# Adding the experts' weighted rows into the output by accumulating scatters, and deeper token and slice passes

## The chip, the cores and the metric

One core of a Trainium2 chip runs the whole program. The metric is the device time of one execution in microseconds (us), as the median of several runs. The engines are TensorE (PE, with its weight loads PEld), VectorE (DVE), ScalarE (ACT), GpSimd (POOL) and SyncE (SP). Each has its own instruction stream; they meet at semaphores.

## The reference, cut to what matters

There are 6250 nodes with 256 features, 200,000 edges sorted by target, and 8 edge types. Two layers follow each other; each has a graph part, a mixing part and a feed-forward part. The second layer's graph part sums neighbours' rows, and its feed-forward part is a mixture of 8 experts, of which each token takes the best two:

```python
def _moe(tokens, router_w, w1, b1, w2, b2):
    probs = jax.nn.softmax(tokens @ router_w.T, axis=-1)
    rw, re = jax.lax.top_k(probs, 2)
    rw = rw / jnp.maximum(rw.sum(-1, keepdims=True), 1e-12)
    combine = zeros((N, E)).at[arange(N)[:, None], re].set(rw)
    out = tokens
    for e in range(E):
        h = gelu(tokens @ w1[e] + b1[e], approximate=False)
        out = out + combine[:, e:e + 1] * (h @ w2[e] + b2[e])
    return out
```

In the kernel `tokens` are the normalised rows, and their sum with the residual is the array to which the experts' rows are added. The first layer's feed-forward part is an attention over 8 heads of 64 slices: every token gets softmax weights over the slices, and the slices' sums of tokens are accumulated over all tokens.

## The kernel before, in words

The nodes lie in 49 tiles of 128 rows (the last has 106). `acc` holds the running result of all tiles in SBUF. The program is a row of stages; after each, all engines meet (`phase_end`). Within a stage every engine walks over the same steps and waits for counts that other engines raise (`wait_ge(*upto(name, count))`). The stages, with their stretch of the span: edge tables (to 107 us), first norm and relation products (to 612), first gather (to 2609), slice pass and slice attention (to 2983), second norm (to 3153), second gather (to 5175), token pass (to 5408), experts and combine (to the end).

**Slice pass** (`f1_` steps; DVE L1544 to L1577, PE L2126 to L2150, ACT L1035 to L1052, POOL L873 to L876). `staged` yields three offsets: in one step DVE takes the softmax maximum of tile u-2, normalises tile u-1 into one of two buffers `a_xn` (L1561), adds and takes statistics of tile u, then finishes the softmax of tile u-2. PE transposes tile u-1, makes its logits (L2137), then transposes the softmax weights of tile u-2 (L2145) and adds weights times rows into four banks (L2148). DVE's normalisation waits until the previous tile's L2148 has read `a_xn` (`f1_u_mm`). POOL raises the variance to the power -1/2 (L876).

**Second gather** (`g1_` steps). 391 groups of four indirect DMAs, each of 128 rows of `z_table`, are issued by POOL (`gather_rows`, L667) into a ring of eight slots. Per group and target tile (440 pairs) DVE makes a one-hot of 128 x 512 (`targets1`, `one_hots`, L1313), two groups ahead; PE multiplies it with the gathered rows (L2007); DVE adds the sum to `acc` (L1389). The loops run over four pairs a turn and load four table entries each turn (`windows`). Beside it, for 49 turns, keys and values of a linear attention are made; ACT has squares, a copy and a root there (L1092 to L1109), and nothing after that.

**Token pass** (`c_` steps). `stepped` yields three offsets. ACT scales the tile (L1125); DVE takes its statistics (L1809 to L1813); POOL the power (L903); DVE normalises into `x4` (L1804), adds into `acc` (L1806); PE transposes (L1889), ACT copies (L1121), PE multiplies by the router (L2311), DVE copies the logits (L1816) in the same step. Every seven tiles (`RB`), `route` picks two experts for the batch in seven parts spread over the next steps, with small chained DVE operations: each token gets a position within each chosen expert's region, counted on PE (`ranks`). POOL scatters each tile of `x4` twice, once per choice, into `xn_by_expert` (L896), twelve tiles behind. At the end, tables are made that say for each of 105 expert tiles which expert it belongs to (`tile_exp`) and where its rows lie (`tile_row`).

**Experts.** 105 tiles of 128 rows, in order of their expert; seven loop turns of 15 (`SPB`); every engine loads its table entries at the head of a turn (`windows`). SP loads the tile (L805) as soon as the tile three before has been transposed; PE transposes it, DVE copies it (L1866), PE makes the hidden rows of the tile before (L2334) and the outputs of the tile before that (L2343), ACT copies the weights and applies the activation (L1150, L1140), DVE adds the bias (L1848), POOL stores the tile in order into `y_by_expert` (L917).

**Combine.** After the last store, POOL gathers for each token tile the two expert rows (L926), six tiles ahead; DVE multiplies them by the weights `cw` and adds them to `acc` (L1878); SP stores `acc` to `out` (L809).

Of the kernel before, what the change touches and what calls it, by code (L numbers as in the profile page):

```python
# [17 lines left out]
FP32 = mybir.dt.float32  # L18
BF16 = mybir.dt.bfloat16
I32 = mybir.dt.int32  # L20
# [35 lines left out]
RB = 7  # L56
NBT = NT // RB
XR = 3 * RB
CAPT = -(-N // P) + 1
NST = (2 * N + NE * (P - 1)) // P  # L60
SPB = 15
SPARE = NST - -(-2 * N // P)
REG = NE * CAPT + SPARE
OR = 6


def build(nc, x, src, dst, etype, gnn0_w, gnn0_root, gnn0_bias, mix_wqkv, mix_wq_t, mix_wproj, mix_bproj,
# [5 lines left out]
    with ctx:  # L73
# [58 lines left out]
        for lane, first, count_, then_ in (  # L132
                ("early_0", "ct_oh", 2 * NT * CPT, "s_t_mm"), ("early_1", "ct_mm", NT * CPT, "s_xt"), ("early_2", "g0_toh", NPR + 3, "s_h_mm"),
                ("early_3", "g0_look_mm", NPR + 2, "s_h"), ("early_4", "g0_wsel", NPR + 1, "s_y_mm"), ("early_5", "g0_wgt", NPR + 1, "s_y"),
                ("early_6", "edges_in", 48, "s_out"), ("early_7", "w0_in", 16 * 9, "w_moe_in"), ("early_8", "gate_w", 4, "o_1"),
                ("early_9", "gate_w_mm", 2, "o_2"), ("early_a", "gate_b", 1, "r_sel"), ("early_b", "kmax", 1, "r_pos"),
# [30 lines left out]
        xs_d = dram("xn_4_by_expert", (REG * P, C))  # L167
        ys_d = dram("y_by_expert", (NST * P, C))

# [30 lines left out]
        zero_row = sb("zero_row", [1, NE], I32)  # L200
# [111 lines left out]
        oh = [ar.take(GRP * P).rearrange("p (j n) -> p j n", j=GRP) for _ in range(4)]  # L312
        woh = [ar.take(GRP * P).rearrange("p (j n) -> p j n", j=GRP) for _ in range(2)]
# [78 lines left out]
        a_xn = [ar.take(C + 1) for _ in range(2)]  # L392
# [38 lines left out]
        ra = [ar.take(RB * 8).rearrange("p (t e) -> p t e", e=8) for _ in range(3)]  # L431
        rb = [ar.take(RB) for _ in range(6)]
        desc8 = ar.take(8)
        base8 = ar.take(8)
# [5 lines left out]
        r_past = ar.take(NST * 8, FP32, 1).rearrange("p (i e) -> p i e", e=8)  # L440
        r_row = ar.take(NST, FP32, 1)
        r_exp8 = ar.take(64).rearrange("p (e j) -> p e j", j=8)
        cw = ar.take(NT * 2).rearrange("p (t k) -> p t k", k=2)
        posf = ar.take(NT * 2).rearrange("p (t k) -> p t k", k=2)
        pos = ar.take(NT * 2, I32).rearrange("p (t k) -> p t k", k=2)
        posy = ar.take(NT * 2, I32).rearrange("p (t k) -> p t k", k=2)
        r_off = ar.take(8)
        r_way = ar.take(NT * 8).rearrange("p (t e) -> p t e", e=8)
        r_ways = ar.take(NT)
# [31 lines left out]
        zero_t = ar.take(C)  # L481
        x4_at = ar.at
        x4 = [ar.take(C) for _ in range(XR)]
        ar = Arena(x4_at)
        o_y = [[ar.take(C) for _ in range(2)] for _ in range(OR)]
        s_x = [ar.take(C) for _ in range(3)]
        s_y = [ar.take(C) for _ in range(3)]
        ar = Arena(after_c)
# [1910 lines left out]
```

## Time and profile before

| | us |
|---|---|
| median of 3 runs | 5775.29 (5770.7 to 5775.91) |
| the profiled execution, its own time | 5788.08 |
| its span, first to last instruction | 5786.4 |
| PE busy | 4094.0 (71%) |
| POOL busy | 3445.6 (60%) |
| DVE busy | 2891.5 (50%) |
| ACT busy | 731.5 (13%) |

The mean granted clock of TensorE was 0.87 of its full speed. A share of busy time is an average over stages with different bounds, so a stage is read by itself: which engine is full in it, and which wait ends last. "Idle before, releaser" in a group of instructions is the time that the engine stood still just before them, with what ended it. PEq, POOLq and so on are an engine's sequencer. Matmul records can overlap, since they are pipelined.

### The profile page before, as it was taken

Reading aid. Unit: us, or ns where it says so; the run is one execution under the profiler, and the core shown is the slowest. Engines: PE = TensorE matmul, PEld = TensorE weight load, DVE = VectorE, ACT = ScalarE, POOL = GpSimd, SP = SyncE. Lnnn points to the kernel's source line nnn. Section 1 sums busy time; section 2 is a strip of 40 time slices with the busy share of each in tenths; the row PEclk is TensorE's granted clock in tenths of the full one; section 3 lists DMA queues with packets and bytes.
Section 4 is the critical chain, followed back from the end, with each engine's and each line's share of the span. In section 5 each row is a group of like instructions: output and inputs, shape, how many; then the busy total and the mean of one; then the engine's idle time right before and its main releaser. Section 6 shows DMA issues by size and latency. Waiting matters only on the chain.

```text
span 5786.4 us, 91330 instructions
## 1 busy us (share of the span) xinstructions
PE 4094.0 (71%) x18466; PEld 2917.2 (50%) x18469; DVE 2891.5 (50%) x8771; ACT 731.5 (13%) x1512; POOL 3445.6 (60%) x3700
## 2 busy tenths in 40 slices
PE   4999677777777777766888667777666666664590
PEld 3555455566555555553456444545444444443580
DVE  6888555555656566656754333333322222236333
ACT  0222111111100000001223000110000000002350
POOL 0111577777777777770002777777777777756326
PEclk8999888988989999978989999899878888775795
DMA  2333444444555555541124333333333333331334
GB/s 84 127 127 132 131 138 139 142 139 143 144 154 161 159 157 163 157 133 63 63 78 155 109 109 109 110 111 111 110 110 110 110 109 110 104 117 62 102 118 138
DMA packets 389679, 701.56 MB, mean 121 GB/s; under 512 B 96061, under 2 KB 259741, under 8 KB 382629
## 3 DMA queue, kind: packets, MB, share of 16 engines
q0 software_dynamic: 165360, 449.59, 26.4%
q10 hardware_dynamic: 135244, 125.67, 7.3%
q1 hardware_dynamic: 89000, 125.45, 6.5%
q8 instruction: 30, 0.49, 0.0%
q14 instruction: 45, 0.36, 0.0%
HBM read 571.07 MB, written 127.70 MB: 121 GB/s over the span
## 4 chain that ended last, share of the span: by engine, by line
POOL 44%; issue 24%; PE 20%; DVE 5%; DMA 4%; ACT 1%; POOLq 1%; SPq 1%; ACTq 0%; DVEq 0%
POOL arena L667 43%; PE bank L1973 6%; DMA arena<-y_table,arena 2%; PE bank L1889 2%; PE bank L2334 2%; PE bank L2199 2%; PE bank L2343 2%; PE bank L2148 1%; PE bank L1956 1%; POOL arena L926 1%; PE bank L1988 1%; PE bank L2311 1%; PE bank L2211 1%; DVE arena L1577 1%; DVE arena L1570 1%
## 5 line engine op out<-in xcount | busy, mean ns | idle before, releaser
L2007 PE MATMUL bank<-arena 128*128 x7040 | 2074.7, 448 | 1123.6 <-SPq L506 925.3
L2007 PEld LDWEIGHTS bank<-arena 128*128 128x128 f32 x7040 | 1499.6, 222 | 1577.2 <-issue 1351.3
L667 POOL DMA_INDIRECT arena<-z_table,arena x1564 | 1526.7, 976 | 493.0 <-issue 474.4
L667 POOL DMA_INDIRECT arena<-y_table,arena x1564 | 1497.4, 957 | 486.2 <-issue 463.7
L1389 DVE TENSOR_TENSOR acc<-acc,bank 128x256 f32 x880 | 367.0, 417 | 1030.7 <-PE bank L2007 1024.5
L1313 DVE TENSOR_TENSOR arena<-iota,dl_t 128x512 bf16<-128x512 f32 (+1 forms) x883 | 606.6, 687 | 133.8 <-issue 98.7
L1433 DVE TENSOR_SCALAR arena<-iota,dl_t,arena 128x128 f32<-128x128 f32 x1764 | 501.1, 361 | 61.0 <-DVE arena L1428 33.1
L1973 PE MATMUL bank<-arena 128*128 128x512 f32 x784 | 354.7, 606 | 7.9 <-issue 7.7
L855 POOL TENSOR_TENSOR arena<-arena,mhalf 128x1 f32<-128x1 f32 x49 | 50.2, 1025 | 509.6 <-DVE arena L1309 509.6
L1404 DVE TENSOR_SCALAR arena<-arena,node_at 128x512 bf16<-128x512 uint16 x443 | 167.7, 378 | 299.0 <-DMA arena<-dst_rows 288.1
L1889 PE MATMUL bank<-ident,arena 128*128 128x128 f32 x700 | 156.5, 309 | 183.8 <-DVE arena L1804 77.1
L1973 PEld LDWEIGHTS bank<-arena 128*128 128x128 f32 x784 | 146.9, 192 | 177.6 <-issue 177.6
L1313 DVE TENSOR_TENSOR arena<-iota,typ_t 128x32 bf16<-128x32 f32 x884 | 174.5, 197 | 106.4 <-issue 98.8
L1889 PEld LDWEIGHTS bank<-ident,arena 128*128 128x128 f32 x700 | 91.8, 152 | 252.0 <-issue 82.8
L876 POOL TENSOR_TENSOR arena<-arena,mhalf 128x1 f32<-128x1 f32 x49 | 27.0, 551 | 297.5 <-DVE arena L1309 297.5
L1419 DVE TENSOR_TENSOR arena<-arena,bank 128x96 f32<-128x96 bf16 x441 | 108.8, 247 | 190.6 <-PE bank L2016 133.9
L2016 PEld LDWEIGHTS bank<-rc,arena 128*128 128x128 bf16 x1768 | 111.3, 102 | 167.0 <-issue 118.1
L917 POOL DMA_DIRECT2D y_by_expert<-arena x105 | 57.0, 543 | 198.8 <-DVE arena L1848 192.2
L944 ACT ACTIVATE arena<-bank 128x512 f32<-128x512 f32 x196 | 117.3, 598 | 367.5 <-PE bank L1973 367.5
L2016 PE MATMUL bank<-rc,arena 128*128 x1768 | 115.9, 177 | 66.8 <-DVE arena L1419 50.0
L1125 ACT ACTIVATE arena<-acc,rdeg 128x256 f32<-128x256 f32 x49 | 24.3, 498 | 1067.0 <-DVEq L548 1067.0
L883 POOL TENSOR_TENSOR arena<-arena,mhalf 128x1 f32<-128x1 f32 x49 | 27.0, 550 | 185.1 <-DVE arena L1309 185.1
(389 smaller groups left out, 4933.3 us busy)
## 6 DMA issues: line engine op xcount, KB each, us to landing
arena<-dst_rows ACTq DMA_DIRECT2D x444, 128.0 KB
y_table<-arena SPq DMA_DIRECT2D x49, 1024.0 KB, 4.3
arena<-xn_t ACTq DMA_DIRECT2D x196, 128.0 KB
arena<-y_table,arena POOLq DMA_INDIRECT x1564
arena<-z_table,arena POOLq DMA_INDIRECT x1564
arena<-xn_by_expert SPq DMA_DIRECT2D x105, 128.0 KB, 2.1
y_by_expert<-arena POOLq DMA_DIRECT2D x105, 128.0 KB, 2.0
xn_t<-arena ACTq DMA_DIRECT2D x98, 128.0 KB, 2.5
```

The costliest lines, as they stand in the source:

```text
L667: pool.indirect_dma_start(out=ring[:, at_:at_ + C], out_offset=None, in_=table, in_offset=bass.IndirectOffsetOnAxis(ap=idx_s[:, k:k + 1], ...
L944: act.activation(ysb[s_][:, 512 * b_:512 * b_ + 512], bank[b_][:, :], ACT.Copy).then_inc(sem("n0_y_act"), 1)
L1313: return dve.tensor_tensor(v, iota[:, 0:wide].unsqueeze(1).broadcast_to([P, GRP, wide]), span(values, g * GRP, GRP).unsqueeze(2).broadcast ...
L1389: dve.tensor_tensor(at(acc, w), at(acc, w), bank[h % 2][:, 0:C], ALU.add).then_inc(sem(pre + "_add"), 1)
L1404: dve.tensor_scalar(oht[h], drow[h], col(node_at, g), None, ALU.is_equal).then_inc(sem("g0_oh"), 1)
L1433: dve.tensor_scalar(woh[b_][:, j, :], iota[:, :], span(dl_t, g * GRP + j, 1), wgt[b_][:, j:j + 1], ALU.is_equal, ALU.mult).then_inc(sem("g ...
L1889: last = pe.transpose(dst_[:, P * k:P * k + P], src_[:, P * k:P * k + P], ident[:, :])
L1973: last = mm(bank[b_][:, :], xnt[s_][:, P * k:P * k + P], w_all[:, k, 512 * b_:512 * b_ + 512], start=k == 0, stop=k == KC - 1)
L2007: last = mm(bank[h % 2][:, 0:C], lhs[:, j, :], rows_, start=j == 0, stop=j == GRP - 1)
L2016: last = mm(bank[7][:, 3 * R * j:3 * R * (j + 1)], oht[h][:, P * j:P * j + P], at(rc3, w), start=True, stop=True)
L2199: last = mm(bank[s][:, 0:C], k_swt[t % 4][:, P * j:P * j + P], f_m[:, j, :], start=False, stop=j == 3)
L2334: last = mm(bank[2 + h % 3][:, P * f:P * f + P], lhs, s_xt[h % 3][:, P * k:P * k + P], start=k == 0, stop=k == KC - 1)
```

## The change

**Slice pass:** `deep` yields four offsets, unrolled; `a_xn` has four buffers; DVE normalises first in its step; PE's weight transposes and sums belong to the tile three steps back, and its transposes of the new tile stand between them.

**Second gather:** the one-hots are made by ACT, as `Relu(1 - (target - column)^2)`, in two buffers of squares; DVE no longer makes them.

**Token pass:** also `deep`; the router product belongs to the tile three steps back. Batches have five tiles (ten batches). The rows in `x4` and `xn_by_expert` are 260 words wide: behind the 256 features stand the token's number, the code of its first expert and two numbers for the weights. Counting starts anew at tile 25, so that each half of the tokens has its own expert regions and its own tables; the first half's tables are made within the loop. SP stores each tile of `acc` to `out` in this pass.

**Experts:** 57 tiles for each half, 114 in all, which alternate between the halves; 19 loop turns of 6. DVE adds the bias into `s_t`, multiplies by the row's weight into `s_y`, and `weigh` takes token numbers and weights out of the loaded rows with three operations of one column. SP's load of a tile waits also for `weigh` of the tile three before. POOL adds the tile's rows into `out` by an accumulating indirect DMA; it waits until the scatter two tiles before has landed. Rows of padding carry a token number past the end and are left out by the bounds check. The combine is gone.

```diff
-RB = 7
-NST = (2 * N + NE * (P - 1)) // P
-SPB = 15
-OR = 6
+RB = 5
+XR = 4 * RB
+XW = C + 4
+HT = 25
+NSH = (2 * HT * P + NE * (P - 1)) // P
+NST = 2 * NSH
+SPB = 6
...
+        def deep():
+            none = (None, None, None)
+            for u in range(NT + 3):
+                yield [(u - k, (u - k) % 2, (u - k) // 2) if 0 <= u - k < NT else none for k in range(4)]
...
@@ SP, token pass
+            for t in range(NT):
+                if t == HT + RB:
+                    zero_rest(0)
+                sp.wait_ge(*upto("c_x34", t + 1))
+                r = rows_of(t)
+                sp.dma_start(out[t * P:t * P + r, :], acc[0:r, t, :]).then_inc(sem("s_out"), 16)
...
@@ SP, experts
                     if due(q - 2):
                         sp.wait_ge(*upto("s_t_mm", q - 2))
                         alone(sp)
+                        sp.wait_ge(*upto("s_wt", 3 * (q - 2)))
+                        alone(sp)
                     sp.dma_start(s_x[h % 3], xs_d[bass.ds(at_[h] * P, P), :]).then_inc(sem(f"s_in{h % 3}"), 16)
-            for t in range(NT):
-                sp.wait_ge(*upto("o_2", t + 1))
...
@@ POOL, experts
-                    pool.dma_start(rows(ys_d, i * SPB + h), s_y[h % 3]).then_inc(sem(f"s_yout{h % 3}"), 16)
+                    if due(q - 1):
+                        earlier = (h + 1) % 3
+                        pool.wait_ge(*upto(f"s_yout{earlier}", 16 * ((q - 2 - earlier) // 3 + 1)))
+                        alone(pool)
+                    pool.indirect_dma_start(
+                        out=out[:, :], out_offset=bass.IndirectOffsetOnAxis(ap=s_tok[h][:, 0:1], axis=0),
+                        in_=s_y[h % 3], in_offset=None, bounds_check=N - 1, oob_is_err=False,
+                        compute_op=ALU.add).then_inc(sem(f"s_yout{h % 3}"), 16)
...
-            for t in range(NT):
-                r = rows_of(t)
-                if due(t - OR + 1):
-                    pool.wait_ge(*upto("o_2", t - OR + 1))
-                for k in range(2):
-                    pool.indirect_dma_start(
-                        out=o_y[t % OR][k][0:r, :], out_offset=None, in_=ys_d[:, :],
...
@@ ACT, second gather
+            def targets1(g, h):
+                sq = off_sq[h % 2]
+                if due(g - 1):
+                    act.wait_ge(*upto("g1_oh", g - 1))
+                for j in range(GRP):
+                    act.activation(sq[:, j, :], iota[:, :], ACT.Square, scale=-1.0, bias=span(dl_t, g * GRP + j, 1)).then_inc(sem("g1_sq"), 1)
+                act.wait_ge(*upto("g1_sq", GRP * (g + 1)))
+                if due(g - 3):
+                    act.wait_ge(*upto("g1_sum_mm", g - 3))
+                act.activation(oh[h], sq, ACT.Relu, scale=-1.0, bias=ones[:, 0:1]).then_inc(sem("g1_oh"), 1)
...
             for i, m1, m2 in gather_bodies(act):
                 for h in range(BPB):
+                    targets1(i * BPB + h + 2, (h + 2) % BPB)
...
@@ DVE, slice pass
+            for (t, s, n), (tb, sb_, nb), (t_, s_, n_), _ in deep():
+                if tb is not None:
+                    dve.wait_ge(*upto("f1_rstd", tb + 1))
+                    if due(tb - 3):
+                        dve.wait_ge(*upto("f1_t", tb - 3))
+                        dve.wait_ge(*upto("f1_u_mm", tb - 3))
+                    dve.tensor_scalar(a_xn[tb % 4][:, 0:C], acc[:, tb, :], a_mv[sb_][:, 0:1], a_rstd[sb_], ALU.subtract, ALU.mult).then_inc(sem("f1_xn"), 1)
...
@@ DVE, second gather
-                    targets1(g + 2, (h + 2) % BPB)
...
@@ DVE, experts
             def expert_out(q, h, ex):
                 dve.wait_ge(*upto("s_y_mm", q + 1))
+                dve.tensor_tensor(s_t[h % 3], bank[5 + h % 3][:, 0:C], b2_b[:, bass.ds(ex, 1), :].rearrange("p a n -> p (a n)"), ALU.add).then_inc(sem("s_t"), 1)
+                dve.wait_ge(*upto("s_t", q + 1))
...
+                dve.tensor_scalar(s_y[h % 3], s_t[h % 3], s_wt[h % SPB][:, 1:2], None, ALU.mult).then_inc(sem("s_y"), 1)
+
+            def weigh(q, h):
+                row = s_x[h % 3]
+                dve.scalar_tensor_tensor(s_wt[h][:, 0:1], row[:, C + 1:C + 2], col(code, q), row[:, C + 2:C + 3], ALU.is_equal, ALU.mult).then_inc(sem("s_wt"), 1)
+                dve.tensor_copy(s_tok[h], row.bitcast(I32)[:, C:C + 1]).then_inc(sem("s_wt"), 1)
+                dve.wait_ge(*upto("s_wt", 3 * q + 2))
+                dve.tensor_tensor(s_wt[h][:, 1:2], s_wt[h][:, 0:1], row[:, C + 3:C + 4], ALU.add).then_inc(sem("s_wt"), 1)
...
                     if due(q - 1):
-                        expert_out(q - 2, (h + 1) % 3, ex[h])
+                        expert_out(q - 2, (h + SPB - 2) % SPB, ex[h])
+                    weigh(q, h)
-            for t in range(NT):
-                dve.wait_ge(*upto(f"o_in{t % OR}", 32 * (t // OR + 1)))
...
@@ PE, token pass
+            for _, _, (t_, s_, n_), (td, sd, nd) in deep():
+                if td is not None:
+                    pe.wait_ge(*upto("c_x4t", td + 1))
...
+                if t_ is not None:
+                    pe.wait_ge(*upto("c_xn", t_ + 1))
```

## Rows read from the trace of the kernel before

**Rows 1.** The page's chain that ended last, shares by engine.

```profile
POOL 44%; issue 24%; PE 20%; DVE 5%; DMA 4%; ACT 1%; POOLq 1%; SPq 1%; ACTq 0%; DVEq 0%
```

**Rows 2.** Stretches: us; PE, PEld, DVE, ACT, POOL busy (instructions); PE clock; DMA share; GB/s.

```profile
2665.00:2940.00 275.00, 227.21 (x843) 123.80 (x843) 194.45 (x441) 66.58 (x134) 24.22 (x44) 1.00 0.18 63
...
4170.00:5160.00 990.00, 639.45 (x2066) 456.38 (x2067) 264.13 (x503) 0.00 (x0) 755.54 (x770) 0.82 0.37 109
5178.00:5355.00 177.00, 81.86 (x329) 58.70 (x329) 114.03 (x467) 38.85 (x101) 97.78 (x118) 0.50 0.24 85
...
5408.00:5650.00 242.00, 219.08 (x1470) 198.39 (x1470) 83.14 (x218) 122.13 (x316) 56.53 (x105) 0.95 0.35 113
5650.00:5786.00 136.00, 0.00 (x0) 0.00 (x0) 47.50 (x98) 0.00 (x0) 94.89 (x99) 0.51 0.47 143
```

**Rows 3.** Second gather's indirect DMAs: busy, mean ns; then min/median/max ns early on.

```profile
L667 POOL DMA_INDIRECT arena<-z_table,arena x1564 | 1526.7, 976 | 493.0 <-issue 474.4
...
L667 POOL DMA_INDIRECT arena<-z_table,arena x186: 945/949/1408, 3163.3 to 3399.9; - x186
```

**Rows 4.** Second gather's timeline: start, duration, of POOL and VectorE about one long DMA.

```profile
4715.04 0.95 POOL L667 DMA_INDIRECT arena<-z_table,arena  x1 [0.30 <-SPq L506]
4715.28 0.69 DVE L1313 TENSOR_TENSOR arena<-iota,dl_t 128x512 f32<-128x512 f32 x1 [1.20 <-issue]
...
4717.39 0.69 DVE L1313 TENSOR_TENSOR arena<-iota,dl_t 128x512 f32<-128x512 f32 x1
4717.55 1.34 POOL L667 DMA_INDIRECT arena<-z_table,arena  x1 [0.30 <-issue]
```

**Rows 5.** ScalarE's activations of 128 columns, group by line.

```profile
L1140 ACT ACTIVATE arena<-bank,arena 128x128 f32<-128x128 f32 x210 | 65.9, 364 | 92.5 <-PE bank L2334 92.4
```

**Rows 6.** Slice pass: VectorE's normalisation, mean ns and what it waits for.

```profile
L1561 DVE TENSOR_SCALAR arena<-acc,arena 128x256 f32 x44 | 18.3, 415 | 52.8 <-PE bank L2148 52.8
```

**Rows 7.** Token pass: chain, from a plain step over one batch of seven.

```profile
5248.50 1.03 PE bank L2311 x4
5251.27 1.03 PE bank L2311 x4
...
5275.61 1.03 PE bank L2311 x4
```

**Rows 8.** Token pass: POOL's step on the timeline, VectorE's wait for the router.

```profile
5251.66 0.57 POOL L903 TENSOR_TENSOR arena<-arena,mhalf 128x1 f32<-128x1 f32 x1
...
5254.75 0.57 POOL L903 TENSOR_TENSOR arena<-arena,mhalf 128x1 f32<-128x1 f32 x1
...
L1816 DVE COPY arena<-bank 128x8 f32<-128x8 f32 x49 | 8.2, 167 | 53.4 <-PE bank L2311 53.4
```

**Rows 9.** Chain at the end of the token pass.

```profile
5400.20 8.07 POOLq L548
```

**Rows 10.** Expert loop: the chain over one turn of 15 tiles.

```profile
5442.77 2.94 issue
...
5447.10 1.67 PE bank L2343 x4
...
5451.60 0.22 PE bank L1889 x2
...
5453.58 0.22 PE bank L1889 x2
...
5477.31 2.87 issue
```

**Rows 11.** Second gather: VectorE's one-hots and the idle time before them.

```profile
L1313 DVE TENSOR_TENSOR arena<-iota,dl_t 128x512 f32<-128x512 f32 x440 | 303.3, 690 | 122.3 <-issue 98.7 <-PE bank L2007 16.5 <-DVE acc L1719 7.1
```

**Rows 12.** DMA issues: KB each, median us from issue to landing.

```profile
arena<-xn_by_expert SPq DMA_DIRECT2D x105, 128.0 KB, 2.1
...
xn_by_expert<-arena POOLq DMA_INDIRECT x98, 2.5
arena<-y_by_expert,arena POOLq DMA_INDIRECT x98, 2.8
```

More of the change, by code:

```diff
@@ L391, in build @@
         a_xin = [ar.take(C) for _ in range(2)]
-        a_xn = [ar.take(C + 1) for _ in range(2)]
+        a_xn = [ar.take(C + 1) for _ in range(4)]
         a_xnt = [ar.take(C) for _ in range(2)]
@@ L1743, in _ @@
             chain(dve.tensor_scalar(desc8, iota[:, 0:8], -1.0, 8.0, ALU.mult, ALU.add))
[L1744 removed]
+            for half in range(2):
+                chain(dve.tensor_scalar(base8[:, 8 * half:8 * half + 8], iota[:, 0:8], float(CAPT * P), float(half * RH * P), ALU.mult, ALU.add))
             row8 = iota[:, 0:8]
@@ L1798, in _ @@
+            for (t, s, n), (tb, sb_, nb), (t_, s_, n_), (td, sd, nd) in deep():
                 if t_ is not None:
@@ L1837, in _ @@
-            chain(dve.tensor_scalar(tile_exp[:, 2:2 + NST], r_row, float(NE - 1), None, ALU.min))
-            chain(dve.tensor_tensor(r_past, r_past, eachi(r_jump), ALU.mult))
-            chain(dve.tensor_reduce(r_row, r_past, AX, ALU.add))
-            dve.tensor_tensor(tile_row[:, :], r_row, iota[0:1, 0:NST], ALU.add).then_inc(sem("r_tiles"), 1)
+                if td is not None:
+                    dve.wait_ge(*upto("c_r_mm", td + 1))
+                    dve.tensor_copy(at(logits, td), bank[3][:, 0:8]).then_inc(sem("c_r"), 1)
+                    for b_ in range(NBT):
+                        after = td - min(RB * b_ + RB, NT) + 1
+                        for part in ((0,), (1, 2, 3), (4, 5), (6,))[after] if 0 <= after < 4 else ():
+                            route(b_, part)
+                    if td == HT + RB - 2:
+                        tables(0)
@@ L1841, in _ @@
+            for part in range(1, 7):
+                route(NBT - 1, part)
+            tables(1)
+            dve.wait_ge(*upto("r_code_mm", 1))
+            dve.tensor_copy(code, bank[6][:, 0:NST]).then_inc(sem("r_code"), 1)
+            dve.wait_ge(*upto("r_code", 1))
             if phase_end(dve):
@@ L2130, in _ @@
                         pe.wait_ge(*upto("f1_xnt", t))
-                    transposes(bank[0], a_xn[s]).then_inc(sem("f1_t"), 1)
+                    transposes(bank[0], a_xn[t % 4]).then_inc(sem("f1_t"), 1)
+                if t_ is not None:
+                    r = rows_of(t_)
+                    for j in range(4):
+                        last = mm(bank[4 + j][:, 0:257], a_sw[s_][0:r, P * j:P * j + P], a_xn[t_ % 4][0:r, :],
+                                  start=t_ == 0, stop=is_last(t_), skip_group_check=True)
+                    last.then_inc(sem("f1_u_mm"), 1)
+                if t is not None:
                     if due(t - 1):
```

320 lines of the change are left out of this document (158 added, 162 removed).

## The prediction

> **What bounds the kernel now.** I read the granted clock of the core first (0.87 on average), then the chain of waits by engine, then busy time by stage, and inside each stage that the diff touches the timeline and the groups by line. The chain is a sum of stages with different bounds: GpSimd (POOL) holds 44% of it and TensorE (PE) 20% [rows 1]. In the second gather (3156 to 5176) POOL issues one indirect DMA after another, 770 in 990 us, while PE, VectorE (DVE) and ScalarE (ACT) all have room and ACT, in its second half, has nothing to do [rows 2]. In the slice pass (its steady part is the row from 2665) PE is busy 227 of 275 us and DVE 194: neither is full, each waits for the other once a tile. In the token pass (5178 to 5355) PE is at half clock and nothing is full: DVE's chain of small operations and POOL's scatters alternate. The expert loop (5408 to 5650) is PE's. The combine at the end has no PE work: POOL gathers, DVE adds, 136 us [rows 2].
>
> **Second gather: DVE's one-hots go to ACT.** The name of the change does not say it, but the diff takes `one_hots` out of DVE here. The gathers' shortest and middle durations are 945 and 949 ns, their mean 976 [rows 3]. The long ones begin while a DVE one-hot (L1313) runs and last until it ends and then the usual time: the one at 4717.55 begins 0.16 us into a one-hot of 0.69 and takes 1.34; the one at 4715.04, into which a one-hot begins later, takes 0.95 [rows 4]. The excess is 1564 x (976 - 949) = 42 us, all on POOL, which sets the end here. I take L1313 as the only cause. Removing L1313 gives 41 us. ACT pays per group four Squares of 128 columns and one Relu of 512: 4 x 0.36 by its nearest activations [rows 5] and for the Relu at most the same, 2.9 us, against 4 x 1.25 = 5.0 us of gathers per group; even with its 2 us of key work per four groups it stays ahead, and it works two groups ahead of PE. Ends: 30 (other stalls appear) to 43.
>
> **Slice pass, four deep.** A tile takes 275/44 = 6.25 us; in it PE is busy 227/44 = 5.2 and DVE 194/44 = 4.4 [rows 2]. The order of before makes DVE's normalisation wait for PE's last product of the previous tile: 52.8 us over 44 tiles [rows 6], and PE's next transposes wait for that normalisation. With four buffers of `a_xn` and PE working one step later, this ring is cut: PE's step and DVE's step (4.4 busy, about 4.8 with gaps) each depend on the other's previous step, so a step is the longer one, about 5.4 us with a gap. 49 x (6.25 - 5.4) = 42, less one more step of filling: 40 us. Ends: 25 and 50 (PE without a gap). POOL's power, one per tile, is covered.
>
> **Token pass, four deep, batches of five.** A plain step is 2.77 us and a batch of seven takes 27.1, so routing adds 27.1 - 7 x 2.77 = 7.7 us per batch of DVE's time [rows 7]. The DVE wait for the router product (L1816, 53.4 us, 1.09 per tile) goes [rows 8]. But what is late next is POOL's power: its result is needed at the start of DVE's next step, so a plain step falls only to about 2.4. Routing is now paid per five tiles and has four more small operations: 8.3/5 = 1.66 a tile instead of 1.10. POOL needs 3.1 us per tile (one power, two scatters) [rows 8] and pushes back in the short steps. Stepping through five tiles gives 19.3 us, 3.86 a tile, against 27.1/7 = 3.87: nothing won. The first half's tables (some 17 operations, 5 us) move into the loop. On the other side fewer scatters are left at the end, 16 instead of 24, 1.27 us each: about 10 us. The slow end after the last scatter, with POOL's 8.07 us, stays [rows 9]. Sum: 5 us won. Ends: 25 won, 15 lost. SP's 49 stores of `out` move here from the end; SP otherwise waits here, and the DMA engines are a quarter busy [rows 2].
>
> **Experts and combine.** Removed: the combine, from 5650 on, and DVE's position arithmetic. Added: nine tiles (114 for 105), 19 loop turns for 7, per tile a multiplication by the weight and three tiny operations on DVE, and an accumulating scatter instead of a plain store. A tile now costs PE 1.98 us, and a loop turn 2.9 us of idleness plus 1.9 for tiles that run slower behind it (a second product of 1.67 us is one): 34.5 - 15 x 1.98 = 4.8 [rows 10]. The idle time is the loading of table entries: DVE's 110 turns with four entries in the gather cost 98.7/110 = 0.9 us each [rows 11], PE's with 15 here 2.9; with six I take 1.4, and half of that slowness, 0.9: 2.3. Per tile, SP's load now also waits for DVE's `weigh` of the tile three back, which stands behind two operations of the size of [rows 6], 0.42 us; from the start of a step to the end of `weigh` I count 1.5 us, then 2.1 of load [rows 12] and 0.5 of signals, 4.1 in all, for which there are two steps: 2.1 a tile rather than 1.98. DVE's own work (three operations of 0.42, three of 0.17 [rows 6, 8], 1.8 with the gaps) fits in that. PE side: 19 x (6 x 2.1 + 2.3) = 283. ACT's work is unchanged.
>
> The scatter is the unknown: POOL issues tile q only when q-2 has landed, so a tile takes at least (L + 0.3)/2, L being issue to landing. No accumulating DMA is in this trace. From below: a plain scatter, 2.5 us. From above: a gather and then a scatter, 2.8 + 2.5 = 5.3 [rows 12]. I take 4.4, the two less one issue of 0.95, since it reads and writes but is issued once. That gives 2.35 a tile, 268 in all, under PE's 283. The page DMA: Bandwidth & Descriptors of the Trainium skill (section on the anatomy of one DMA) puts a DMA at 2.0 us plus bytes over 436 GB/s. That would be about 2.6 us for twice the bytes, an estimate from the page: by it the pair of scatters never binds and the sum is the same, by the 5.3 of the rows it is 40 us worse. The trace's 2.5 for one copy is near the page; no run here shows an accumulation. The same page (how a descriptor splits) says that pieces not aligned to 256 bytes cost additional transactions, which speaks against the widened rows of 1040 bytes. The trace has only rows of 1024 there, and a price from it is not to be had.
>
> With 4 us of head and 6 of tail (last product, scaling, scatter) the stage takes 293 against 5786.4 - 5408.3 = 378 now [rows 9]: 85 us won. Ends: PE at 1.98 with turns of 1.2: 19 x 13.1 + 10 = 259, 119 won; L = 5.3 and turns on top: 19 x (6 x 2.8 + 2.3) + 10 = 373, 5 won.
>
> **Sum.** 41 + 40 + 5 + 85 = 171 us. The profiled execution took 5788.1 us, 1.7 more than its span and 12.8 above the median of the runs (5775.3). 5788.1 - 171 = 5617 in its terms, 5604 in the median's: I say 5605. All good ends: 237 won, 5538. All bad ends: 45 won, 5730.
>
> **Rivals.**
> (a) The accumulation costs as much as a gather and a scatter, L = 5.3 or a little more. For it: the transfer must read and then write the same row. Then POOL's wait sets the tile at 2.8, the stage takes 330 to 373, and the total is 5640 to 5685. It shows as POOL waiting for a landing while PE waits for DVE. 20%.
> (b) Loop turns cost what they cost today, 4.8 each, since the clock falls at each: 19 x (6 x 2.1 + 4.8) + 10 = 341, so 5653. For it: slow tiles behind a stop [rows 10]. Against it: half as long a stop. 13%.
> (c) Slower than before: the rows of one accumulating scatter are not overlapped. 128 rows over 16 engines are 8 each; if each needs the whole time that a scatter takes without its issue, 2.5 - 0.95 [rows 4, 12], L is 8 x 1.55 + 0.95 = 13.4 us. Then a tile takes 6.85, the stage 791, and the total is 5775 - 86 + 413 = 6102. It decides from L = 7.9 on (114 x 4.1 + 10 = 477 eats the other 86 us and 0.2%). Against it: plain scatters of 128 rows land in 2.5 [rows 12], so plain rows do overlap. 7%.
> (d) The one-hots don't free POOL, or ACT's waits for PE's key products make PE late: then 41 us stay, and the total is 5645. Against it: rows 4 are clear, and ACT has 2 us of room a group. 5%.
>
> **How the numbers follow.** The forecast (5545 to 5640) has 55%; (a) 20, (b) 13, (d) 5, (c) 7. The range takes in (a), (b) and (d), and below nearly all the good ends of the terms: 5545 to 5695. A measurement of this kernel can tell about 0.2%, 12 us, from no change. Everything but (c) is faster by more than that, even with all bad ends together; only an L just short of (c)'s point would come out the same: faster 0.91, same 0.02, slower 0.07.
>
> **What would show it.** Right: gathers of the second stage at a mean near 950 ns and that stage about 40 us shorter; the slice pass at 5.4 us a tile with PE's idle time gone; the token pass within 15 us of today; no gathers after the last expert tile, and some 15 us per turn of the expert loop. Wrong: POOL's idle time in the expert loop ended by a DMA landing, and turns of 17 us or more (a, or c if far more); PE's half clock in each turn (b); second-stage gathers still above 970 ns (d).

## The result and the profile after

The changed kernel takes 5555.3 us (median of four runs, 5550.7 to 5559.0) where the kernel before, run beside it, takes 5775.6: a ratio of 0.962, 95% interval 0.9603 to 0.9636, or 220 us less. The forecast was 5605 with a range of 5545 to 5695. The profiled execution after took 5559.0 with a span of 5557.2, so the two spans differ by 229.2.

The span splits at three instants: the first and the last gather from `z_table`, and the end of the token pass, which is the end of GpSimd's 8.07 us in [rows 9]. The gathers' groups of the kernel before and of the one after give the first two (shortest, middle and longest duration in ns, then first and last start):

```profile
L667 POOL DMA_INDIRECT arena<-z_table,arena x1564: 943/949/1477, 3163.3 to 5165.6; - x196
```

```profile
L679 POOL DMA_INDIRECT arena<-z_table,arena x1564: 942/946/1144, 3084.2 to 5038.4; - x196
```

The chain of waits at the end of the token pass after gives the third (start, length, what):

```profile
5256.85 8.08 POOLq L554
```

| stretch | before | after | less | forecast |
|---|---|---|---|---|
| start to first `z_table` gather (holds the slice pass) | 3163.3 | 3084.2 | 79.1 | 40 |
| first to last `z_table` gather | 2002.3 | 1954.2 | 48.1 | 41 |
| last gather to the end of the token pass | 242.7 | 226.5 | 16.2 | 5 |
| experts (and combine) to the end | 378.1 | 292.3 | 85.9 | 85 |

The four terms add up to the 229. The slice pass gave nearly twice its term; the experts gave theirs. One trace of each kernel fixes a stretch only to some 10 us: in the other traces with the same work there, the first stretch reads 3150 to 3160 before and 3076 to 3089 after, the second 1996 to 2000 before and 1954 to 1960 after. So part of the 48 belongs to the execution of the kernel before that was profiled; by these traces the second gather is some 44 us shorter.

The steady stretches after (us; PE, PEld, DVE, ACT, POOL busy; PE clock; DMA share; GB/s), to be held against [rows 2], show it:

```profile
2665.00:2855.00 190.00, 190.00 (x781) 115.65 (x780) 175.64 (x412) 61.56 (x123) 22.53 (x42) 1.00 0.25 85
4100.00:5030.00 930.00, 605.87 (x1993) 433.90 (x1992) 114.97 (x266) 423.60 (x1109) 703.39 (x745) 0.84 0.39 112
5058.00:5218.00 160.00, 75.45 (x315) 57.80 (x315) 126.97 (x565) 37.20 (x100) 101.67 (x120) 0.50 0.41 138
5265.00:5540.00 275.00, 241.74 (x1555) 200.91 (x1555) 176.08 (x664) 129.68 (x336) 167.64 (x109) 0.99 0.62 101
```

In the slice pass TensorE is now busy in every microsecond, at full clock as before. In the second gather ScalarE is busy where it had nothing to do, and VectorE is busy for 12% of the time instead of 27%. The token pass is still at half clock (0.50).

**Slice pass.** In the kernel before TensorE waits three times a tile. Its groups of instructions by line, 2665 to 2940, 44 tiles (busy, mean ns, idle before and what ended it):

```profile
L2137 PE MATMUL bank<-arena 128*128 128x512 f32 x177 | 88.0, 619 | 8.7 <-ACT arena L1040 8.7
...
L2145 PE MATMUL bank<-ident,arena 128*128 128x128 f32 x176 | 28.9, 287 | 11.6 <-DVE arena L1577 11.6
L1889 PE MATMUL bank<-ident,arena 128*128 128x128 f32 x90 | 19.6, 300 | 27.5 <-DVE arena L1561 27.5
```

The wait for the normalisation (L1561) is 27.5 us of these 47.8; the others are for ScalarE's copy (8.7) and for the softmax weights (L1577, 11.6). After, 2665 to 2855, 41 tiles, against these lines and [rows 6]:

```profile
L2211 PE MATMUL bank<-arena 128*128 128x512 f32 x166 | 82.4, 618 | 0.0
L2202 PE MATMUL bank<-arena 128*128 128x257 f32 x328 | 77.9, 380 | 0.0
...
L2192 PE MATMUL bank<-ident,arena 128*128 128x128 f32 x164 | 24.7, 273 | 0.0
...
L1593 DVE TENSOR_SCALAR arena<-acc,arena 128x256 f32<-128x256 f32 x41 | 16.8, 409 | 0.0
L1949 PE MATMUL bank<-ident,arena 128*128 128x128 f32 x82 | 15.7, 273 | 0.0
```

VectorE's normalisation (L1593) no longer waits at all, and no product of TensorE does. A tile takes 190/41 = 4.63 us. TensorE's timeline (start, length) shows how products follow each other:

```profile
2701.25 1.98 PE L2211 MATMUL bank<-arena 128*128 128x512 f32 x4
2703.07 0.60 PE L2192 MATMUL bank<-ident,arena 128*128 128x128 f32 x4
2703.50 0.38 PE L1949 MATMUL bank<-ident,arena 128*128 128x128 f32 x2
2703.72 1.90 PE L2202 MATMUL bank<-arena 128*128 128x257 f32 x8
```

The four logit products end at 2701.25 + 1.98 = 2703.23, and the next transposes have begun at 2703.07: 0.16 us of the tail of one group lies under the start of the next.

**Second gather.** The gathers and ScalarE's one-hots, over the whole stage, against [rows 3]:

```profile
L679 POOL DMA_INDIRECT arena<-z_table,arena x1564 | 1479.0, 946 | 492.3 <-issue 471.2 <-DMA arena<-idx_t 16.2 <-SPq L512 4.9
...
L1117 ACT ACTIVATE arena<-iota,dl_t 128x128 f32<-128x128 f32 x1768 | 558.6, 387 | 276.3 <-PE bank L2329 274.1 <-SPq L554 2.2
L1121 ACT ACTIVATE arena<-arena,ones 128x512 f32<-128x512 f32 x442 | 318.9, 722 | 308.5 <-PE bank L2067 271.1
```

**Token pass.** The powers of the 49 tiles, before and after, give the length of the loop:

```profile
L903 POOL TENSOR_TENSOR arena<-arena,mhalf x49: 550/568/576, 5178.0 to 5356.9; 128x1 f32<-128x1 f32 x49
```

```profile
L929 POOL TENSOR_TENSOR arena<-arena,mhalf x49: 548/566/614, 5051.3 to 5220.3; 128x1 f32<-128x1 f32 x49
```

That is 178.9/48 = 3.73 us a tile before and 169.0/48 = 3.52 after. From the last power to the end it was 51.4 and is 44.6.

**Experts.** The chain over one turn of six tiles, to be held against [rows 10]:

```profile
5340.61 1.41 DVEq L577
...
5342.80 1.15 PE bank L2402 x8
...
5346.71 2.50 DMA arena<-xn_by_expert
...
5356.88 1.15 PE bank L2402 x8
```

VectorE's loading of table entries (DVEq L577) stands ahead of its copy at each turn's head, and TensorE's products (L2402, the head of the next turn 14.1 us later) behind that; within the turn the chain goes through SyncE's load of the rows. Over 5285 to 5530 the scatters and TensorE's transposes read:

```profile
L948 POOL DMA_INDIRECT out_x<-arena x101 | 156.3, 1548 | 90.2 <-DMA out_x<-arena 41.2 <-issue 26.8 <-DVE arena L1914 22.2
...
L1949 PE MATMUL bank<-ident,arena 128*128 128x128 f32 x202 | 41.6, 287 | 14.7 <-DMA arena<-xn_by_expert 7.9 <-issue 3.8 <-DVE arena L1932 1.6
```

101 scatters in 245 us are 2.43 us a tile, 14.6 a turn. An accumulating scatter holds GpSimd for 1.55 us, and 41 of the 90 us of its idle time end with a landing: the scatters take part in pacing the loop.

### The profile page after: what moved, and what is told of

It is laid out like the page before. It is cut to its first block and busy times, and to the rows that moved or that the text cites. A ratio compares the mean times of both kernels' runs of the same rounds, so it can differ in the third digit from the quotient of the medians.

```text
span 5557.2 us, 96583 instructions
## 1 busy us (share of the span) xinstructions
PE 4077.2 (73%) x18597; PEld 2915.6 (52%) x18600; DVE 2681.1 (48%) x8840; ACT 1575.7 (28%) x3752; POOL 3419.5 (62%) x3615
## 5 line engine op out<-in xcount | busy, mean ns | idle before, releaser
L2067 PE MATMUL bank<-arena 128*128 x7040 | 2047.9, 444 | 1089.5 <-SPq L512 882.4
L2067 PEld LDWEIGHTS bank<-arena 128*128 128x128 f32 x7040 | 1480.5, 219 | 1528.4 <-issue 1309.4
L679 POOL DMA_INDIRECT arena<-z_table,arena x1564 | 1479.0, 946 | 492.3 <-issue 471.2
L1117 ACT ACTIVATE arena<-iota,dl_t 128x128 f32<-128x128 f32 x1768 | 558.6, 387 | 276.3 <-PE bank L2329 274.1
L1121 ACT ACTIVATE arena<-arena,ones 128x512 f32<-128x512 f32 x442 | 318.9, 722 | 308.5 <-PE bank L2067 271.1
L878 POOL TENSOR_TENSOR arena<-arena,mhalf 128x1 f32<-128x1 f32 x49 | 50.2, 1025 | 515.3 <-DVE arena L1351 515.3
L1355 DVE TENSOR_TENSOR arena<-iota,dl_t 128x512 bf16<-128x512 f32 x441 | 302.4, 686 | 6.3
L948 POOL DMA_INDIRECT out_x<-arena x114 | 176.6, 1549 | 125.3 <-DVE arena L1914 50.2
L2033 PEld LDWEIGHTS bank<-arena 128*128 128x128 f32 x784 | 148.7, 195 | 180.9 <-issue 180.9
L1037 ACT ACTIVATE arena<-bank 128x256 f32<-128x256 f32 x49 | 18.8, 384 | 523.6 <-PE bank L2142 523.6
L899 POOL TENSOR_TENSOR arena<-arena,mhalf 128x1 f32<-128x1 f32 x49 | 26.9, 549 | 222.5 <-DVE arena L1351 222.5
```

The source lines that it names most:

```text
L679: pool.indirect_dma_start(out=ring[:, at_:at_ + C], out_offset=None, in_=table, in_offset=bass.IndirectOffsetOnAxis(ap=idx_s[:, k:k + 1], ...
L948: pool.indirect_dma_start(out=out[:, :], out_offset=bass.IndirectOffsetOnAxis(ap=s_tok[h][:, 0:1], axis=0), in_=s_y[h % 3], in_offset=None ...
L1117: act.activation(sq[:, j, :], iota[:, :], ACT.Square, scale=-1.0, bias=span(dl_t, g * GRP + j, 1)).then_inc(sem("g1_sq"), 1)
L1121: act.activation(oh[h], sq, ACT.Relu, scale=-1.0, bias=ones[:, 0:1]).then_inc(sem("g1_oh"), 1)
L1355: return dve.tensor_tensor(v, iota[:, 0:wide].unsqueeze(1).broadcast_to([P, GRP, wide]), span(values, g * GRP, GRP).unsqueeze(2).broadcast ...
L2033: last = mm(bank[b_][:, :], xnt[s_][:, P * k:P * k + P], w_all[:, k, 512 * b_:512 * b_ + 512], start=k == 0, stop=k == KC - 1)
```

## The experiments

Medians are compared with the kernel before run on the same chip (5778.3 beside the first four, 5775.5 beside the next, 5776.2 beside the last). A stage length of the experts is the span less the end of the 8 us piece, as above, from the profile of that run.

### Each part alone

`slice_alone` and `onehots_alone` are the kernel before with one part of the change. Their diffs are those parts of the change, described and in part shown above.

> Before, with the slice pass of the change alone. Theory: the new order leaves TensorE no idle time in that pass, and its groups of products follow each other without the pipeline emptying between them, so a tile takes TensorE's own 4.62 us of the trace after instead of 6.25: 49 x 1.63 = 80 us less, 5690 to 5705, with TensorE busy without a break. Rival: the slice pass is worth the 40 us that were forecast (5735), and the rest of the gain before the experts comes from parts that act together.

Measured: 5703.4, ratio 0.9871 (0.9855 to 0.9888), 75 us less. TensorE has no idle time in the pass (us; PE, PEld, DVE, ACT, POOL busy; PE clock; DMA share; GB/s):

```profile
2665.00:2855.00 190.00, 189.98 (x781) 115.81 (x781) 175.14 (x409) 61.56 (x123) 22.49 (x41) 1.00 0.26 85
```

So the part alone brings what it brings in the whole, and the forecast's 40 was half of it.

> Before, with the one-hots of the second gather on ScalarE and nothing else changed. Theory: 1564 gathers go from a mean of 976 ns to 946 to 950, and the time falls by 41 to 47 us, to 5728 to 5735. Rival: those 30 ns a gather belong to other work, and the stage keeps its length: over 5760.

Measured: 5737.0, ratio 0.9926 (0.9910 to 0.9943), 41 us less: the theory's lower end, and the forecast of this term to the microsecond.

```profile
L668 POOL DMA_INDIRECT arena<-z_table,arena x1564 | 1483.4, 948 | 493.1 <-issue 472.8 <-DMA arena<-idx_t 16.6 <-SPq L507 3.7
```

With 75 and 41, 104 of the 220 us are left to the token pass, the experts and the combine. These hang together by the rows' new layout and were not tried apart; by the table above they are 16 and 86.

### What in the slice pass makes the gain

```diff
-            for u in range(4): yield stages(u)
-            with eng.Fori(2, NT // 2) as i: ...
+            for u in range(NT + 2):
+                yield stages(u)
```

> Before, with the loop of its slice pass written out and nothing else changed: the same order of work and two buffers. Theory: the order and the buffers make the gain, a loop turn per two tiles costs nothing that shows, so the pass stays at 6.2 to 6.25 us a tile and the time within 12 us of before (5763 to 5778). Rival: the loop's turns and its register-indexed addresses were the cost; then writing it out takes most of the 80 us, 5700 to 5720.

Measured: 5777.6, ratio 1.000 (0.9991 to 1.001). The normalisation waits as it did, 1.27 us a tile:

```profile
L1557 DVE TENSOR_SCALAR arena<-acc,arena 128x256 f32<-128x256 f32 x31 | 12.8, 414 | 39.5 <-PE bank L2144 39.5
```

So the loop cost nothing that shows, and the rival is out. The other way round, the order without the fourth buffer:

```diff
-        a_xn = [ar.take(C + 1) for _ in range(4)]
+        a_xn = [ar.take(C + 1) for _ in range(3)]
...
-                    if due(tb - 3):
-                        dve.wait_ge(*upto("f1_u_mm", tb - 3))
+                    if due(tb - 2):
+                        dve.wait_ge(*upto("f1_u_mm", tb - 2))
```

> After, with three buffers for the slice pass's normalised rows instead of four; the order stays. VectorE's normalisation then waits for the products of the step before again, as in the kernel before. Theory: it is the order that keeps TensorE fed: those products now stand ahead of the 2.4 us of logit products and the next transposes, so the normalisation still comes in time: within 12 us of after. Rival: the fourth buffer is what cuts the wait; without it VectorE's wait for TensorE comes back, and 30 to 50 us with it: 5585 or more.

Measured: 5553.0, against 5552.0 of the changed kernel beside it. The normalisation's group has no wait in it:

```profile
L1593 DVE TENSOR_SCALAR arena<-acc,arena 128x256 f32<-128x256 f32 x41 | 16.7, 407 | 0.0
```

The fourth buffer is not what makes the gain: the sums of tile u-3 now stand ahead of the logits and the next transposes, so the normalisation that waits for them has over 2 us to spare (2701.25 to 2703.50 on the timeline above). The third buffer is part of the new order, since a tile's rows now live a step longer. The order of before with a third buffer was not run, so the two are not separated. Such a buffer bears on the wait for the normalisation only, 27.5 of the 47.8 us that TensorE waits before; the new order ends the other two waits as well.

### Which VectorE work holds up a gather

```diff
-                one_hots(oh[h], P, dl_t, g)
+                for j in range(GRP):
+                    one = dve.tensor_scalar(oh[h][:, j, :], iota[:, :],
+                                            span(dl_t, g * GRP + j, 1), None, ALU.is_equal)
```

> Before, with each one-hot of 512 columns on VectorE written as four operations of 128 columns with one tensor input and a per-partition scalar, in place of one with two tensor inputs. Theory: it is the form with two tensor inputs that holds up a gather which begins under it; with one input the gathers' mean falls to 955 ns or less and the time by 33 us or more, to 5742 or below. Rival: any work of VectorE of that length (1.44 us a group against 0.69) holds them up, so the mean stays at 976 or rises, and the time is 5775 or more.

Measured: 5748.6, ratio 0.9950 (0.9933 to 0.9966), 30 us less: short of the 33 named, but far from the rival's nothing. The mean of the gathers is what the theory said:

```profile
L667 POOL DMA_INDIRECT arena<-z_table,arena x1564 | 1485.6, 950 | 492.8 <-issue 473.4 <-DMA arena<-idx_t 16.7 <-SPq L506 2.7
...
L1639 DVE TENSOR_SCALAR arena<-iota,dl_t 128x128 f32<-128x128 f32 x1768 | 396.7, 303 | 132.9 <-issue 96.4 <-PE bank L2009 23.5 <-DVE acc L1721 7.6
```

VectorE works longer here (four times 0.30 us a group against 0.69 [rows 11]), and the gathers are 26 ns shorter in the mean. The edit also cuts the work into shorter pieces, which by itself would shorten a wait. The trace of the kernel before leaves that reading little room, for it has long VectorE operations of other forms beside the gathers. All 136 gathers of more than 1 us overlap a one-hot. Of the gathers that begin at least 0.03 us into an operation, the 121 under a one-hot (L1313, both inputs in SBUF) take 1289 ns in the mean; the 47 under a reduction of 1024 columns (L1658, one input, 1.22 us) take 948, at most 972; the 36 under an operation of 512 columns with one input in a PSUM bank (L1693, 0.69 us) take 948. Two of these, start and length:

```profile
3178.14 1.22 DVE L1658 TENSOR_REDUCE arena<-arena 128x16 f32<-128x1024 f32 x1 [3.00 <-ACT arena L1094]
...
3178.77 0.95 POOL L667 DMA_INDIRECT arena<-z_table,arena  x1 [0.31 <-issue]
...
3183.74 0.69 DVE L1693 TENSOR_TENSOR arena<-bank,arena 128x512 f32<-128x512 f32 x1
3183.79 0.94 POOL L667 DMA_INDIRECT arena<-z_table,arena  x1 [0.30 <-issue]
```

So it is the operation with two tensor inputs from SBUF that they wait for, not VectorE's work as such.

The Trainium skill, in SBUF — State Buffer (who interferes with whom), says that a VectorE instruction with two inputs in SBUF contends with a GpSimd instruction that reads SBUF, which agrees with this. The same section reports a probe in which a `tensor_tensor` did not stall DMAs, and infers as the reason that making their descriptors needs only the write side. Here, with row numbers read from SBUF, it does hold them up, by 976 - 950 = 26 ns on the mean of 1564.

### What paces the expert loop

Four edits of the changed kernel, each taking away one suspect or doubling it. Their effects are small: each ratio has an interval of about 9 us to either side, and the changed kernel itself gave 5555.3 and 5552.0 in two sets of runs. The stage lengths come from one execution each; three traces with the changed kernel's loop read 292.3, 291.5 and 293.4, so 2 us there mean nothing. `no_add` leaves the addition out:

```diff
                         in_=s_y[h % 3], in_offset=None, bounds_check=N - 1, oob_is_err=False,
-                        compute_op=ALU.add)
+                        )
```

> After, with the expert tiles' scatters as plain copies: the addition into the output is left out, so rows overwrite one another. Theory: the loop is set by TensorE, by loads and by the stops at each turn, and the scatter's length is hidden: within 15 us of after (5540 to 5558), with a shorter issue on GpSimd (0.95 us for 1.55) and a landing of 2.5 us for 4.4. Rival: GpSimd's wait for the scatter before the last sets the tile; then a landing of 2.5 us takes the wait away and 30 us or more go (below 5525).

Measured: 5539.8, 12 to 15 less than the changed kernel in its two sets of runs (5552.0, 5555.3), and a stage of 274.7 us for 292.3: the time is at the theory's edge, but with 18 us of the stage the scatter is not hidden. The scatter as a plain copy, over 5285 to 5530:

```profile
L948 POOL DMA_INDIRECT out_x<-arena x107 | 104.7, 978 | 141.1 <-issue 81.1 <-DVE arena L1913 56.8 <-DMA out_x<-arena 3.2
```

0.98 us of GpSimd instead of 1.55, and the waits for a landing are gone (3 us). A third thing changes with it: SyncE's loads of the same rows land sooner, in a median of 2.0 us where the changed kernel's take 2.4. Their issues in the changed kernel and here (KB each, median us to landing):

```profile
arena<-xn_by_expert SPq DMA_DIRECT2D x114, 130.0 KB, 2.4
```

```profile
arena<-xn_by_expert SPq DMA_DIRECT2D x114, 130.0 KB, 2.0
```

Which of the three is worth how much of the 18 us was not tried apart.

`loads_twice` loads the entries of a turn in two halves:

```diff
-                ex = windows(dve, i * SPB, SPB, tile_exp, NE - 1)
                 for h in range(SPB):
+                    if h % 3 == 0:
+                        ex = [None] * h + windows(dve, i * SPB + h, 3, tile_exp, NE - 1)
```

and likewise on PE, ACT and SP.

> After, with each turn of the expert loop loading its table entries in two halves of three (four on ScalarE) on every engine, so 19 more stops and no more turns of the loop. Theory: a stop costs what stands ahead of TensorE's products at a turn now, 2.0 to 2.9 us a turn in all, of which the loading is about 1.4: 19 x 1.4 = 27 us more, 5575 to 5595. Rival a: stops are hidden by the next wait for a load: within 10 us of after. Rival b: the clock falls at each stop and a stop costs 4.8: 5645.

Measured: 5550.5, a stage of 289.2. The theory said 27 us more; nothing came, as rival a has it, but not quite for its reason. TensorE's wait for loads falls from 7.9 us to 2.1, probably because SyncE reaches the first load of a turn after three entries instead of six:

```profile
L1952 PE MATMUL bank<-ident,arena 128*128 128x128 f32 x204 | 41.4, 284 | 3.3 <-DMA arena<-xn_by_expert 2.1 <-DVE arena L1935 0.2
```

Its wait for VectorE's copy (L2402 of the changed kernel) rises from 12.3 us to 21.6 over the same 245 us. What a second stop costs comes back at the loads, as far as these waits show. There is therefore no fixed price per stop, where the forecast had one.

`six_loads` gives the rows six buffers:

```diff
-        s_x = [ar.take(XW) for _ in range(3)]
+        s_x = [ar.take(XW) for _ in range(SPB)]
...
-                    if due(q - 2):
-                        sp.wait_ge(*upto("s_t_mm", q - 2))
+                    if due(q - 5):
+                        sp.wait_ge(*upto("s_t_mm", q - 5))
```

> After, with six buffers instead of three for the expert tiles' rows, so that SyncE loads six tiles ahead. Theory: the waits of TensorE for loads in the loop (8.1 us before its transposes, and the chain's 18% in the window read) go, and a turn falls from 14.6 to 13.5 us: 15 to 25 us less, 5530 to 5540. Rival: the stops of VectorE at the turn's head come at the same place and take over: within 5 us of after.

Measured: 5547.7, 4 to 8 less, with a stage of 283.8: between theory and rival. The waits for loads are gone, and the chain of waits has a new owner:

```profile
L1949 PE MATMUL bank<-ident,arena 128*128 128x128 f32 x208 | 40.6, 277 | 10.1 <-DVE arena L1932 8.4 <-issue 1.6
```

```profile
by line: DMA out_x<-arena 73.5%; issue 17.6%; POOL out_x L948 12.8%; POOLq L948 0.7%; POOLq L942 0.7%; POOLq L512 0.6%; POOLq L946 0.3%; POOLq L526 0.3%
...
5338.49 3.74 DMA out_x<-arena
...
5354.44 4.31 DMA out_x<-arena
```

```profile
L948 POOL DMA_INDIRECT out_x<-arena x104 | 161.6, 1554 | 108.8 <-DVE arena L1914 68.9 <-DMA out_x<-arena 23.9 <-issue 16.0
```

104 scatters in 245 us: 2.36 us a tile. From a scatter's start to its landing it is 3.7 to 4.3 us here (median of the stage 3.8), and some 0.8 us pass until the one behind it starts; two are under way, so (4.0 + 0.8)/2 = 2.4 a tile. A share of the chain is not what one would gain: three quarters of this chain are landings, and the next runs show what the addition is worth.

`late_table` moves VectorE's entries behind its first copy of the turn:

```diff
-                ex = windows(dve, i * SPB, SPB, tile_exp, NE - 1)
                 for h in range(SPB):
...
                     dve.tensor_copy(s_xt[h % 3], bank[h % 2][:, 0:C])
+                    if h == 0:
+                        ex = windows(dve, i * SPB, SPB, tile_exp, NE - 1)
```

> After, with VectorE loading its table entries of a turn behind its first copy for TensorE instead of ahead of it. Theory: at a turn TensorE waits for that copy, which stands behind 0.8 to 1.75 us of loading; now the loading is behind it and 10 to 20 us go, 5535 to 5545. Rival: the loading only moves the wait to the next product or the scatter: within 5 us of after.

Measured: 5544.4, 8 to 11 less, with a stage of 286.0: the theory's lower end. TensorE's wait for VectorE's copy, 12.3 us in the changed kernel over 5285 to 5530, falls:

```profile
L2403 PE MATMUL bank<-arena 128*128 128x128 f32 x832 | 115.2, 281 | 5.7 <-DVE arena L1931 5.2 <-ACT arena L1192 0.2
```

### The edits together

> The changed kernel itself, unchanged, so that the next ones are compared with it on the same chip: 5550 to 5560.

Measured: 5552.0, ratio 0.9613 (0.9600 to 0.9626), a stage of 291.5.

> After, with both edits: six buffers for the expert tiles' rows, and VectorE's table entries loaded behind its first copy of a turn. Theory: once loads and entries are out of the way, GpSimd's scatters pace the loop, at the 2.36 us a tile that the trace with six buffers shows (1.55 of issue, 0.65 to 0.8 ahead of it, or a landing of 3.7 to 4.4), so the two edits don't add: 5540 to 5548, no better than the better of the two. Rival: TensorE still paces it, and the gains of 8 and 11 us add up: 5533 to 5538.

Measured: 5543.8, ratio 0.9599 (0.9586 to 0.9612), a stage of 281.4. The two edits gave 8 and 6 us of the stage, and together 10: they add only in part, near to what the theory said, and the chain is again two thirds scatters' landings. The medians are 8.2 us apart (0.15%). The intervals of the two ratios overlap, while the five runs of each kernel do not (5542.2 to 5545.7 against 5548.7 to 5560.0), so as a faster version this is likely but not shown.

> The same two edits with plain copies for the accumulating scatters: the addition into the output is left out. Theory: with the scatters out of the way as well nothing is left beside TensorE, and a tile falls to 2.0 to 2.1 us: 114 x 2.05 + 10 = 244 us for the stage in place of 292, 5500 to 5515. Rival: stops at the turns, the clock behind them or VectorE's 1.55 us of work a tile with its gaps still hold a tile at 2.3: 5530 to 5540, as without the two edits.

Measured: 5529.9, a stage of 264.6. The addition is worth 17 us of the stage here, where it was worth 18 with loads and entries in their old places: its price adds to theirs. The theory's 244 is missed by 20; the rival's number came. TensorE's timeline over one turn, and one piece of the chain in it:

```profile
5345.93 1.03 PE L2411 MATMUL bank<-arena 128*128 x4
...
5347.95 1.03 PE L2411 MATMUL bank<-arena 128*128 x4
...
5349.44 1.16 PE L2402 MATMUL bank<-arena 128*128 128x128 f32 x8 [0.24 <-DVE arena L1930]
5350.44 1.03 PE L2411 MATMUL bank<-arena 128*128 x4
...
5354.48 1.03 PE L2411 MATMUL bank<-arena 128*128 x4
...
5356.46 1.03 PE L2411 MATMUL bank<-arena 128*128 x4
5358.28 0.43 PE L1949 MATMUL bank<-ident,arena 128*128 128x128 f32 x2 [0.80 <-issue]
5359.51 1.03 PE L2411 MATMUL bank<-arena 128*128 x4
```

```profile
5346.52 0.82 DVEq L577
```

From one tile's second products to the next's it is 1.98 us where nothing is waited for (5354.48 to 5356.46). But those of 5345.93 and 5359.51 are six tiles and 13.6 us apart, not 11.9: 1.1 are lost at the head (5356.46 to 5359.51 is 3.05), and 0.5 between 5347.95 and 5350.44, where TensorE waits for a copy that VectorE makes behind its entries. The other turns lose less: over 5285 to 5520 the scatters go by at 235/107 = 2.20 us a tile, 13.2 a turn, so a turn loses 1.3 in the mean:

```profile
L948 POOL DMA_INDIRECT out_x<-arena x107 | 104.7, 978 | 129.7 <-issue 72.6 <-DVE arena L1913 55.2 <-DMA out_x<-arena 2.0
```

Entries are what is left: 114 x 1.98 + 10 = 236, and 19 times 1.3 us bring it to 261 of the 264.6.

## Why the prediction was right, and where its sizes were off

**Second gather: right.** 41 forecast, 41 alone, some 44 in the whole. Gathers at 946 ns in the mean, as said. One reading of [rows 4] is a little off: a held gather doesn't last until the one-hot ends "and then the usual time". The one at 4717.55 has 0.53 us of the one-hot before it and takes 0.39 longer than usual, so its first 0.14 us run beside the one-hot. The term did not use this. ScalarE needs 1.26 + 0.72 = 2.0 us a group on its timeline, less than the 2.9 allowed. Rival (d) is out.

**Slice pass: the mechanism right, the size off by half.** The step that failed is "a step is the longer one, about 5.4 us with a gap". The 5.2 us of TensorE in it were its busy time per tile in the kernel before, and busy time holds the tail of every group of products that ends before a wait. Taking the waits away takes the tails too: the same products (the logits' mean is 618 ns for 619, the transposes' 273 for 287 and 300) fill 4.63 us instead of 5.16. Three waits a tile with a tail of 0.16 us each are 0.48 of these 0.53, which is an estimate from one place on the timeline. VectorE's 4.4 us with gaps still fit under that. 49 x (6.25 - 4.63) = 79 is the term, where 40 stood with an end at 50. The prediction named one of TensorE's three waits, and gave the cut to "four buffers of `a_xn` and PE working one step later": three buffers do the same.

**Token pass: 16 instead of 5, inside the ends.** "Nothing won" failed: the loop, which was to get 5 us longer by the tables, is 10 shorter, 0.2 us a tile. VectorE waits for the power at only 20 of the 49 normalisations, 14.9 us in all, so five tiles don't take the 19.3 us that were stepped through; by the mean they take 17.6. That this is the cause was read from the trace and not tried by an edit. The tail was forecast 10 us shorter and is 6.8.

**Experts and combine: the sum right, by other parts.** Forecast 293, measured 292.3; that they agree so closely is luck, since several parts were off both ways. TensorE's tile without a wait is 1.98 us, not 2.1. A turn costs no fixed 2.3 us: twice the stops cost nothing. In their place stand waits for loads and for VectorE's entries (8 and 6 us of the stage when taken away one by one) and the scatters. The term for the scatter, 2.35 a tile, "under PE's 283", came out at 2.36, from a landing of 3.7 to 4.3 us and 0.8 to the next start where 4.4 and 0.3 stood. It is not hidden, though the forecast had it so: without the addition the stage is 17 to 18 us shorter, alone and together with the other two edits. The load of 2.1 us came out at 2.4. The forecast had left the widened rows of 1040 bytes without a price; with plain scatters these rows land in 2.0 us, against 2.1 for the 1024 bytes of before [rows 12] (scattered to, in the token pass, in 2.6 against 2.5), so it is the accumulating scatters beside them, not their width, that goes with the longer load.

By the fit in the section on the anatomy of one DMA in the Trainium skill's DMA: Bandwidth & Descriptors the prediction estimated 2.6 us for the accumulation; the trace shows 3.7 to 4.3, and the measurement decides.

**Rivals.** (a) needed a landing of 5.3 and has a median of 3.8; (b) needed 4.8 us a turn, and a turn in which only stops are left loses 1.3 in the mean, at a granted clock of 0.99 over 5265 to 5540, so the clock doesn't fall at each; (c) needed 7.9. None of them came, and none had been given more than 20%. The total came out 50 us below the forecast: in spans, 39 of the slice pass, 11 of the token pass, 7 of the gather and 1 of the experts, less 9 by which the two profiled executions stand differently to their medians.

## What to carry to other kernels

A busy time read where an engine waits several times a tile overstates what the engine needs once it doesn't wait; take the floor of a step from products that follow each other without a gap. Take suspects away one by one and together: here loads (8 us of the stage) and entries (6) hide each other in part, 10 together, while the addition is worth 17 or 18 either way. A large share of the chain of waits, two thirds for the scatters' landings, is no measure of the gain. An operation of VectorE with two tensor inputs in SBUF, beside a stream of GpSimd's indirect gathers, was paid for by GpSimd: giving it to ScalarE won 41 us here, writing it with one input 30.

## What was not expected of the hardware

- An accumulating scatter of 128 rows holds GpSimd for 1.55 us, a plain one with the same indices 0.98.
- Four operations with one tensor input, 1.2 us of VectorE a group, hold up GpSimd's gathers hardly at all (950 ns in the mean against 946 to 948 with the one-hots on ScalarE), one of 0.69 us with two inputs in SBUF by 26 to 30 ns on the mean.
- Loads of 128 rows of 1040 bytes land in a median of 2.4 us beside accumulating scatters and in 2.0 beside plain ones.
- Writing out a loop of 22 turns with register-indexed addresses changed the time by nothing that can be measured (1.000, 0.9991 to 1.001).
